# Choosing the pairs of a product-key look-up in two halves of four heads, in every node tile

## The chip, the cores and the metric

The kernel runs on one core of a Trainium2 chip, in float32 throughout. The time is the device time of one execution in microseconds (us). In the profile, PE is TensorE's matmul, PEld its weight load, DVE is VectorE, ACT is ScalarE, POOL is GpSimd and SP is SyncE. L555 means line 555 of the kernel.

## The reference, cut to what matters

A graph network layer runs over 1250 nodes and 21250 edges. Behind it comes a feed-forward layer with product keys, and this is what the change is about. Per node and head, two score vectors of 256 are cut to their 8 best, the 64 sums of pairs are cut to their 8 best again, and these 8 index a table of 65536 rows for both `w_down` and `w_up`:

```python
s1t, i1 = lax.top_k(s1, TOP_K)
s2t, i2 = lax.top_k(s2, TOP_K)
all_scores = (s1t[..., :, None] + s2t[..., None, :]).reshape(-1, N_HEADS, TOP_K * TOP_K)
all_idx = (i1[..., :, None] * N_KEYS + i2[..., None, :]).reshape(-1, N_HEADS, TOP_K * TOP_K)
scores, best = lax.top_k(all_scores, TOP_K)
indices = jnp.take_along_axis(all_idx, best, axis=-1)
w_d = w_down[indices]
w_u = w_up[indices]
inner = jnp.einsum('bd,bhkd->bhk', x, w_d)
vals = jax.nn.relu(inner) * jax.nn.softmax(scores, axis=-1)
out = jnp.einsum('bhk,bhkd->bd', vals, w_u)
```

## The kernel before, in words

The nodes are padded to 1280 and cut into 10 tiles of 128. A first stage (to about 1000 us) works on tables and edges and is not touched. The second stage goes tile by tile. A tile has 8 heads of 8 picks, so 64 picks; a group is the 8 picks of one head, `h` = 0 to 7. Tiles 0, 1, 8 and 9 are written out, tiles 2 to 7 are three rounds of a loop with two tiles each (`run_tiles`), in which waits are on register values. Every engine has its own queue in program order, with waits on semaphores written by hand.

For each pick j of tile t:

- GpSimd gathers 128 rows of 4 KB (`w_down` and `w_up` side by side) into slot `j % 24` of a ring (L555). It waits until TensorE has used the slot's last contents. As 64 is not a multiple of 24, slot 0 was last used by pick 48 of the tile before.
- VectorE multiplies the down half with the normalised node and the pick's probability and sums it (L834, the inner product).
- ScalarE makes a diagonal matrix of the result, after ReLU (L681), in one of 8 slots.
- TensorE multiplies the diagonal with the up half and adds it to the output (L967; two matmul records for each pick).

Among the groups of tile t stands the work for later tiles. In order, behind VectorE's group h:

- h = 1 to 4: the look-up of two heads of tile t+1 (`look_up_head`, L740 and L744: the 8 best and their places), which waits for TensorE's scores (L913). The scores wait for ScalarE's copy of the queries (L603), and these for TensorE's queries (L901).
- parts of the graph layer's node work for tile t+2: among them mish at h = 3 (L702), node_y at h = 4 (L709 to L715, which waits for the product with W4, L858), node_x2 at h = 6.
- h = 5: `finish`, the choice of pairs for tile t+1 and all eight heads (L761 to L788). It is a chain of 11 linked steps; L781 writes the indices and adds 1 to `f_idx`, then VectorE waits for `f_e`, ScalarE's exponentials (`exps`, L621), and L785 to L788 make the probabilities.

ScalarE's own queue at h = 4 is: copies of the queries of heads 6 and 7 (L603), `keep_x2` (L617), `node_h` (L590, which waits for TensorE's transposes of mish), then the eight diagonals of group 4. At h = 6 stand one part of the node work, `exps` and the diagonals of group 6. TensorE, at h = 4, does the transposes, the queries and scores of heads 6 and 7 and the product with W4 ahead of the picks of group 4.

Tile 8 has look-ups and a choice but no node work; tile 9 has neither. The choice for tile 0, ahead of the first tile, is already made in two halves.

Of the kernel before, what the change touches and what calls it, by code (L numbers as in the profile page):

```python
# [6 lines left out]
def gnn_peer_kernel(nc, x, src_cols, dst_cols, dst_row, ea_t, W1, b1, W2, b2, W3, b3, W4, b4,  # L7
# [22 lines left out]
    HEADS, TOPK = 8, 8  # L30
    HALF = keys_t.shape[0] // 2
    NKEYS = keys_t.shape[1] // HEADS
    PICKS = HEADS * TOPK
# [11 lines left out]
    with ctx:  # L45
# [3 lines left out]
        def sem(name):  # L49
            return ctx.enter_context(nc.semaphore(name))  # L50
# [4 lines left out]
        def static(i):  # L55

            return isinstance(i, int)

        def need(eng, s, value):

            if not isinstance(value, int) or value > 0:
                eng.wait_ge(s, value)

        def wait_alone(eng, s, value):


            need(eng, s, value)
            if not isinstance(value, int):
                eng.sem_inc(passed, 1)
# [320 lines left out]
        f_m, f_top, f_fin, f_e, f_idx = (sem(n) for n in ("f_m", "f_top", "f_fin", "f_e", "f_idx"))  # L390
        f_in, f_dg, f_pe, f_o = (sem(n) for n in ("f_in", "f_dg", "f_pe", "f_o"))
        f_m2, f_rc, f_prob, f_xc, f_xr = (sem(n) for n in ("f_m2", "f_rc", "f_prob", "f_xc", "f_xr"))
# [69 lines left out]
        HH = HEADS // 2  # L462
# [11 lines left out]
        def before_in_slot(j):  # L474

            return j - RING if j >= RING else j + RING * (slot_uses(j) - 1) - PICKS
# [18 lines left out]
        def run_tiles(eng, tile):  # L495

            tile(0, 0, True, True)
            tile(1, 0, True, True)
            with eng.Fori(1, NT // 2 - 1) as i:
                tile(0, i, True, True)  # L500
                tile(1, i, True, True)
            tile(0, NT // 2 - 1, True, False)
            tile(1, NT // 2 - 1, False, False)
# [37 lines left out]
        def nodes_pool(pool):  # L541
                def tile(s, i, look, node):
                    t = 2 * i + s
                    wait_alone(pool, f_idx, 1 if static(t) and t == 0 else t + 2)
                    for j in range(PICKS):
                        k = j % RING
                        if static(t) and t == 0 and j == FREE_SLOTS:
                            pool.wait_ge(f_xc, 1)
                            pool.wait_ge(f_xr, 1)
                        if static(t) and t == 0 and j == PICKS // 2:  # L550
                            pool.wait_ge(f_idx, 2)

                        if not static(t) or t * PICKS + j >= RING:
                            wait_alone(pool, f_pe, t * PICKS + before_in_slot(j) + 1)
                        pool.indirect_dma_start(  # L555
                            out=ring[k], out_offset=None, in_=w_du,
                            in_offset=bass.IndirectOffsetOnAxis(ap=idx[:, s, j:j + 1], axis=0),
                            bounds_check=NKEYS * NKEYS - 1, oob_is_err=True).then_inc(f_w[k], 16)
                run_tiles(pool, tile)

        def nodes_act(act):
# [13 lines left out]
                def node_exp(u, w=steady):  # L575
                    act.wait_ge(m_x, u + 1)
                    act.activation(w.MU, w.MX, ACT.Exp).then_inc(m_u, 1)
# [14 lines left out]
                def node_norm(u, m, w=steady):  # L592
                    act.wait_ge(m_mv, 2 * u + m + 1)
                    act.activation(w.lv[:, 0:1], w.mv[:, 1:2], ACT.Ln, bias=eps[0:R, :]).then_inc(m_lv, 1)
                    act.wait_ge(m_lv, 2 * u + m + 1)
                    act.activation(w.lv[:, 1:2], w.lv[:, 0:1], ACT.Exp, scale=-0.5).then_inc(m_rs, 1)


                def look_up_head(tq, h):
                    q = tq * HEADS + h  # L600
                    act.wait_ge(f_q, q + 1)
                    need(act, f_s, 2 * (q - 1))
                    act.activation(qh[:, h % 2, 0:R], q_bank[h % 2][:, 0:R], ACT.Identity,  # L603
                                   bias=bqc[:, h:h + 1]).then_inc(f_qs, 1)

                def transposed(tq):
                    act.wait_ge(f_T, tq + 1)
                    act.activation(xqT[:, :, 0:R], by_chunk(banks[4]), ACT.Copy).then_inc(f_xT, 1)

                def keep_xf(tq, s, w=steady):  # L610
                    act.wait_ge(m_xf, tq + 1)
                    need(act, f_in, (tq - 1) * PICKS)
                    act.activation(xc[:, s, :], w.xf, ACT.Copy).then_inc(f_xc, 1)
# [5 lines left out]
                def exps(n, lo=0, hi=HEADS):  # L619
                    act.wait_ge(f_fin, n * FIN + 2)  # L620
                    act.activation(ex[:, lo:hi], ex[:, lo:hi], ACT.Exp).then_inc(f_e, 1)  # L621

                def node_first(u):
                    node_xn(u)
                    node_agg(u)
# [26 lines left out]
                def tile(s, i, look, node):  # L652
                    t = 2 * i + s
                    for h in range(HEADS):
                        if look and h == 1:
                            transposed(t + 1)
                        if node and h == 1:
                            node_first(t + 2)
                        if look and 1 <= h <= 4:
                            look_up_head(t + 1, 2 * h - 2)  # L660
                            look_up_head(t + 1, 2 * h - 1)
                        if look and h == 2:
                            keep_xf(t + 1, 1 - s)
                        if look and h == 4:
                            keep_x2(t + 1, 1 - s, i + s)
                        if node:
                            if h == 2:
                                node_exp(t + 2)
                            if h == 3:
                                node_log(t + 2)  # L670
                            if h == 4:
                                node_h(t + 2)
                            if h in (6, 7):
                                node_norm(t + 2, h - 6)
                        if look and h == 6:
                            exps(t + 2)
                        for j in range(h * TOPK, (h + 1) * TOPK):
                            act.wait_ge(f_in, t * PICKS + j + 1)
                            if not static(t) or t * PICKS + j >= DSLOTS:
                                act.wait_ge(f_pe, t * PICKS + j - DSLOTS + 1)  # L680
                            act.activation(dg[:, j % DSLOTS, 0:R], ident[0:R, 0:R], ACT.Relu,  # L681
                                           scale=inner[:, s, j:j + 1]).then_inc(f_dg, 1)
                run_tiles(act, tile)

        def nodes_dve(dve):
# [109 lines left out]
                def output(t, s):  # L795
                    dve.wait_ge(f_xr, t + 1)
                    dve.wait_ge(f_pe, (t + 1) * PICKS)
                    dve.tensor_tensor(xr[:, s, :], banks[s][0:R, :], xr[:, s, :], ALU.add).then_inc(f_o, 1)
# [24 lines left out]
                def tile(s, i, look, node):  # L823
                    t = 2 * i + s
                    dve.wait_ge(f_xc, t + 1)
                    dve.wait_ge(f_prob, t + 2)
                    if not static(t) or t >= 2:
                        dve.wait_ge(f_dg, (t - 1) * PICKS)
                    for h in range(HEADS):
                        for k in range(TOPK):  # L830
                            j = h * TOPK + k
                            dve.wait_ge(f_w[j % RING], 16 * (t * slot_uses(j % RING) + j // RING + 1))
                            need(dve, f_in, t * PICKS + j - 1)
                            dve.scalar_tensor_tensor(junk[:, j % 2, :], ring[j % RING][:, 0:D], prob[:, s, h, k:k + 1],  # L834
                                                     xc[:, s, :], ALU.mult, ALU.mult,
                                                     accum_out=inner[:, s, j:j + 1]).then_inc(f_in, 1)
                        if look and 1 <= h <= 4:
                            look_up_head(t + 1, 2 * h - 2)
                            look_up_head(t + 1, 2 * h - 1)
                        if node and h != 5:  # L840
                            NODE_PARTS[h](t + 2)
                        if h == 1 and (not static(t) or t > 0):
                            output(t - 1, 1 - s)
                        if look and h == 5:
                            finish(t + 2, t + 1, 1 - s)
                run_tiles(dve, tile)
                output(NT - 1, 1)

# [425 lines left out]
```

## Time and profile before

| | |
|---|---|
| median of 3 runs | 1982.35 us (1980.65 to 1983.32) |
| the profiled execution's own time | 1983.17 us |
| its span, first to last instruction | 1981.5 us |
| PE, DVE, ACT, POOL busy | 90%, 73%, 55%, 69% of the span |
| mean granted TensorE clock, as a share of full speed | 0.963 |
| L555, 620 of the 640 gathers: busy, idle before | 656.0 us, 330.4 us |
| L967, 1240 records of picks on PE: busy, idle before | 590.7 us, 94.6 us |
| L834, inner products: busy, idle before | 435.8 us, 101.2 us |

Each group of the profile's costliest instructions has its busy time, then the time for which the engine was idle ahead of it and who ended that. Idleness of an engine that isn't on the path costs nothing, so a large figure there is a question and no answer. A timeline row is start, duration, engine, line, operation, and in brackets the idle time before it with its releaser. Durations of neighbours overlap by about 0.1 us, so stretches are measured from start to start.

### The profile page before, as it was taken

Reading aid. Unit: us, or ns where it says so; the run is one execution under the profiler, and the core shown is the slowest. Engines: PE = TensorE matmul, PEld = TensorE weight load, DVE = VectorE, ACT = ScalarE, POOL = GpSimd, SP = SyncE. Lnnn points to the kernel's source line nnn. Section 1 sums busy time; section 2 is a strip of 40 time slices with the busy share of each in tenths; the row PEclk is TensorE's granted clock in tenths of the full one; section 3 lists DMA queues with packets and bytes.
Section 4 is the critical chain, followed back from the end, with each engine's and each line's share of the span. In section 5 each row is a group of like instructions: output and inputs, shape, how many; then the busy total and the mean of one; then the engine's idle time right before and its main releaser. Section 6 shows DMA issues by size and latency. Waiting matters only on the chain.

```text
span 1981.5 us, 26722 instructions
## 1 busy us (share of the span) xinstructions
PE 1779.0 (90%) x5258; PEld 819.1 (41%) x5258; DVE 1440.0 (73%) x3483; ACT 1096.8 (55%) x1779; POOL 1360.1 (69%) x1186
## 2 busy tenths in 40 slices
PE   7869999999999999999869998989798979898887
PEld 3324444444444444444335444445343434444321
DVE  2157888888888888887376878787778777878854
ACT  1168999999999999899213333333233323333322
POOL 2076888888888888886147577767676766676775
PEclk9989999999999999999979999999899989999899
DMA  8396888888888888887259799989898989898997
GB/s 297 125 310 126 168 171 170 167 169 171 170 167 169 169 171 169 168 169 145 47 199 374 292 401 360 406 321 400 341 377 313 404 339 363 318 403 318 385 393 305
DMA packets 176295, 516.71 MB, mean 261 GB/s; under 512 B 21984, under 2 KB 33247, under 8 KB 176065
## 3 DMA queue, kind: packets, MB, share of 16 engines
q0 software_dynamic: 145600, 475.08, 77.2%
q1 hardware_dynamic: 28176, 36.19, 5.2%
q10 hardware_dynamic: 2416, 4.46, 0.6%
q14 instruction: 85, 0.69, 0.1%
q8 instruction: 18, 0.29, 0.1%
HBM read 454.89 MB, written 60.76 MB: 260 GB/s over the span
## 4 chain that ended last, share of the span: by engine, by line
PE 53%; DVE 14%; issue 13%; ACT 7%; DMA 3%; POOL 2%; SPq 1%; DVEq 0%; ACTq 0%; POOLq 0%
PE bank L967 17%; PE bank L1173 15%; PE bank L858 5%; PE bank L1166 4%; ACT wide L1060 4%; PE bank L901 4%; PE bank L913 4%; DVE wide L1089 3%; PE bank L1150 3%; DVE wide L1128 3%; POOL wide L555 2%; DVE wide L834 2%; DMA wide<-in_w_du,w 1%; ACT wide L1071 1%; DMA wide<-in_ea_t 1%
## 5 line engine op out<-in xcount | busy, mean ns | idle before, releaser
L555 POOL DMA_INDIRECT wide<-in_w_du,w x620 | 656.0, 1058 | 330.4 <-issue 145.9
L967 PE MATMUL bank<-wide 128*128 128x512 f32 x1240 | 590.7, 626 | 94.6 <-ACT wide L681 90.9
L1173 PE MATMUL bank<-w,wide 128*128 128x512 f32 x1360 | 621.9, 600 | 0.0
L834 DVE SCALAR_TENSOR_TENSOR wide<-wide,w 128x512 f32<-128x512 f32 x620 | 435.8, 750 | 101.2 <-DMA wide<-in_w_du,w 88.6
L967 PEld LDWEIGHTS bank<-wide 128*128 128x128 f32 x1240 | 238.1, 199 | 435.0 <-issue 235.3
L681 ACT ACTIVATE wide<-ident,w 128x128 f32<-128x128 f32 x640 | 232.4, 397 | 321.2 <-DVE wide L834 310.6
L1173 PEld LDWEIGHTS bank<-w,wide 128*128 128x128 f32 x1360 | 245.8, 191 | 308.4 <-issue 308.2
L1031 POOL DMA_INDIRECT agg_d<-wide x170 | 289.7, 1704 | 68.0 <-issue 27.1
L1017 POOL DMA_INDIRECT wide<-P_d,wide x170 | 205.5, 1209 | 124.6 <-DVE wide L1103 73.8
L1128 DVE SCALAR_TENSOR_TENSOR wide<-wide 128x1024 f32<-128x1024 f32 (+1 forms) x174 | 209.1, 1202 | 62.9 <-ACT wide L1060 62.7
L1057 ACT ACTIVATE wide<-wide 128x1024 f32<-128x1024 f32 (+1 forms) x174 | 179.4, 1031 | 93.0 <-DVE wide L1089 86.4
L1017 POOL DMA_INDIRECT wide<-Q_d,wide x170 | 174.1, 1024 | 52.0 <-issue 52.0
L1060 ACT ACTIVATE wide<-wide,ln 128x1024 f32<-128x1024 f32 (+1 forms) x174 | 194.2, 1116 | 0.0
L1089 DVE TENSOR_TENSOR wide<-bank,b 128x512 f32<-128x512 f32 x170 | 116.9, 688 | 101.8 <-PE bank L1173 101.8
L1066 ACT ACTIVATE wide<-wide 128x1024 f32<-128x1024 f32 (+1 forms) x174 | 177.9, 1023 | 5.0 <-DVE wide L1117 4.9
L1049 ACT ACTIVATE wide<-wide 128x1024 f32<-128x1024 f32 (+1 forms) x174 | 178.7, 1027 | 0.1
L603 ACT ACTIVATE wide<-bank,bqc 128x128 f32<-128x128 f32 x80 | 29.2, 367 | 257.1 <-PE bank L901 256.9
L1150 PE MATMUL bank<-ident,wide 128*128 128x128 f32 x680 | 107.5, 281 | 47.7 <-DVE wide L1128 27.2
L1150 PEld LDWEIGHTS bank<-ident,wide 128*128 128x128 f32 x680 | 78.5, 142 | 164.4 <-DVE wide L1128 67.6
L1117 DVE TENSOR_SCALAR wide<-wide 128x1024 f32<-128x1024 f32 (+1 forms) x174 | 121.6, 699 | 5.1 <-ACT wide L1057 5.0
L740 DVE MAX8 w<-bank 128x8 f32<-128x256 f32 x160 | 60.3, 418 | 89.5 <-PE bank L913 89.5
L1098 DVE TENSOR_TENSOR wide<-wide 128x512 f32<-128x512 f32 x170 | 120.6, 710 | 5.9
(108 smaller groups left out, 1553.8 us busy)
## 6 DMA issues: line engine op xcount, KB each, us to landing
wide<-in_w_du,w POOLq DMA_INDIRECT x620, 7.0
agg_d<-wide POOLq DMA_DIRECT2D x22, 256.0 KB, 10.7
wide<-in_ea_t SPq DMA_DIRECT2D x85, 64.0 KB, 3.3
wide<-in_x SPq DMA_DIRECT2D x20, 256.0 KB, 6.4
wide<-agg_d SPq DMA_DIRECT2D x20, 256.0 KB, 8.0
w1a<-in_W SPq DMA_DIRECT2D x4, 1024.0 KB, 11.0
wide<-P_d,wide POOLq DMA_INDIRECT x170, 4.4
wide<-Q_d,wide POOLq DMA_INDIRECT x170, 3.8
```

Of the source, the lines that this page charges most:

```text
L555: pool.indirect_dma_start(out=ring[k], out_offset=None, in_=w_du, in_offset=bass.IndirectOffsetOnAxis(ap=idx[:, s, j:j + 1], axis=0), boun ...
L681: act.activation(dg[:, j % DSLOTS, 0:R], ident[0:R, 0:R], ACT.Relu, scale=inner[:, s, j:j + 1]).then_inc(f_dg, 1)
L834: dve.scalar_tensor_tensor(junk[:, j % 2, :], ring[j % RING][:, 0:D], prob[:, s, h, k:k + 1], xc[:, s, :], ALU.mult, ALU.mult, accum_out=i ...
L967: pe.matmul(banks[s][0:R, :], dg[:, j % DSLOTS, 0:R], ring[j % RING][:, D:2 * D], start=(j == 0), stop=(j == PICKS - 1)).then_inc(f_pe, 1)
L1017: pool.indirect_dma_start(out=G[:, k, m, :], out_offset=None, in_=table, in_offset=bass.IndirectOffsetOnAxis(ap=gix[:, m, k:k + 1], axis=0 ...
L1031: pool.indirect_dma_start(out=agg_d[t % 2], out_offset=bass.IndirectOffsetOnAxis(ap=six[:, k:k + 1], axis=0), in_=H[:, k, D:2 * D] if plai ...
L1049: act.activation(v, v, ACT.Ln, bias=1.0).then_inc(e_ln, 1)
L1057: act.activation(U[:, p % 2, lo:hi], X[:, p % 4, lo:hi], ACT.Exp).then_inc(e_u, 1)
L1060: act.activation(v, v, ACT.Exp, bias=ln2[0:R, :], scale=-1.0).then_inc(e_r, 1)
L1128: dve.scalar_tensor_tensor(H[:, p % HS, lo:hi], V[:, p % 2, lo:hi], 1.0, X[:, p % 4, lo:hi], ALU.subtract, ALU.mult, reverse0=True).then_i ...
L1150: last = pe.transpose(Tb[t % 2][:, 128 * k:128 * k + R], H[:, t % HS, 128 * k:128 * (k + 1)], ident[0:R, 0:R])
L1173: last = pe.matmul(Wb[t % 2][0:R, :], hT[:, t % 2, k, 0:R], w2[:, k, :], start=(k == 0), stop=(k == KC - 1))
```

## The change

`finish` is called twice for each tile with a successor: behind the fourth group of inner products (h = 3) for heads 0 to 3, and behind the sixth (h = 5) for heads 4 to 7. The semaphores `f_idx`, `f_prob`, `f_e` and `f_fin` so advance twice for each tile and their goals follow. ScalarE has an `exps` for each half, at the start of h = 4 (behind `node_h`) and of h = 6. GpSimd waits for the first half's indices at a tile's start and for the second half's at pick 32.

```diff
         def nodes_pool(pool):
                 def tile(s, i, look, node):
                     t = 2 * i + s
-                    wait_alone(pool, f_idx, 1 if static(t) and t == 0 else t + 2)
+                    wait_alone(pool, f_idx, 2 * t + 1)
                     for j in range(PICKS):
...
-                        if static(t) and t == 0 and j == PICKS // 2:
-                            pool.wait_ge(f_idx, 2)
+                        if j == PICKS // 2:
+                            wait_alone(pool, f_idx, 2 * t + 2)
...
+                        if look and h == 4:
+                            exps(2 * t + 2, 0, HH)
                         if look and h == 6:
-                            exps(t + 2)
+                            exps(2 * t + 3, HH, HEADS)
...
                     dve.wait_ge(f_xc, t + 1)
-                    dve.wait_ge(f_prob, t + 2)
+                    dve.wait_ge(f_prob, 2 * t + 2)
...
+                        if look and h == 3:
+                            finish(2 * t + 2, t + 1, 1 - s, 0, HH)
                         if look and h == 5:
-                            finish(t + 2, t + 1, 1 - s)
+                            finish(2 * t + 3, t + 1, 1 - s, HH, HEADS)
```

## Rows read from the trace of the kernel before

**Rows 1.** The page, part 1: busy time of each engine over the span.

```profile
PE 1779.0 (90%) x5258; PEld 819.1 (41%) x5258; DVE 1440.0 (73%) x3483; ACT 1096.8 (55%) x1779; POOL 1360.1 (69%) x1186
```

**Rows 2.** First gather to next: PE, PEld, DVE, ACT, POOL; clock, DMA share, GB/s.

```profile
1880.30:1965.30 85.00, 73.29 (x140) 21.93 (x138) 49.10 (x130) 25.74 (x64) 65.79 (x63) 1.00 1.00 390
sum 849.90, PE 766.29 PEld 361.61 DVE 642.73 ACT 280.82 POOL 610.03; mean PE 85.14 PEld 40.18 DVE 71.41 ACT 31.20 POOL 67.78
```

**Rows 3.** GpSimd's timeline at the boundaries of tiles 3 and 4, 8 and 9.

```profile
1390.62 1.00 POOL L555 DMA_INDIRECT wide<-in_w_du,w  x1 [0.30 <-issue]
1398.95 1.42 POOL L555 DMA_INDIRECT wide<-in_w_du,w  x1 [7.33 <-PE bank L967]
...
1880.30 1.04 POOL L555 DMA_INDIRECT wide<-in_w_du,w  x1 [0.30 <-PE bank L967]
```

**Rows 4.** The other engines' timelines at tile 3's end of choice and pick 48.

```profile
1393.78 0.23 DVE L781 SCALAR_TENSOR_TENSOR w<-w 128x64 int32<-128x64 f32 x1 [0.15 <-DVE w L780]
...
1394.71 0.75 DVE L834 SCALAR_TENSOR_TENSOR wide<-wide,w 128x512 f32<-128x512 f32 x1
...
1395.50 0.40 ACT L681 ACTIVATE wide<-ident,w 128x128 f32<-128x128 f32 x1 [9.06 <-DVE wide L834]
...
1395.96 16.37 PE L967 MATMUL bank<-wide 128*128 128x512 f32 x32 [6.89 <-ACT wide L681]
```

**Rows 5.** The chain of waits in tile 3: start, us, what.

```profile
1310.71 14.15 PE bank L967 x32
...
1371.70 1.84 PE bank L858 x4
```

**Rows 6.** VectorE's timeline in tile 3, mish to choice.

```profile
1361.75 0.67 DVE L702 SCALAR_TENSOR_TENSOR wide<-wide 128x512 f32<-128x512 f32 x1
...
1370.93 0.76 DVE L740 MAX8 w<-bank 128x8 f32<-128x256 f32 x2 [3.13 <-PE bank L913]
...
1375.44 0.69 DVE L709 TENSOR_TENSOR wide<-bank,wide 128x512 f32<-128x512 f32 x1 [1.49 <-issue]
...
1378.30 0.75 DVE L834 SCALAR_TENSOR_TENSOR wide<-wide,w 128x512 f32<-128x512 f32 x1 [0.38 <-issue]
...
1383.69 0.22 DVE L761 CAST w<-w 128x128 f32<-128x128 uint32 x1
```

**Rows 7.** ScalarE's timeline in tile 3 at h = 4, and L621's min/median/max ns.

```profile
1369.79 0.62 ACT L617 ACTIVATE wide<-wide 128x512 f32<-128x512 f32 x1
1370.31 0.59 ACT L590 ACTIVATE wide<-bank 128x512 f32<-128x512 f32 x1
1370.78 2.44 ACT L681 ACTIVATE wide<-ident,w 128x128 f32<-128x128 f32 x8
...
L621 ACT ACTIVATE w<-w x11: 229/256/257, 1007.9 to 1865.8; 128x64 f32<-128x64 f32 x9, 128x32 f32<-128x32 f32 x2
```

**Rows 8.** VectorE: half in the prologue, whole in tiles 0 and 2.

```profile
1006.45 0.20 DVE L761 CAST w<-w 128x64 f32<-128x64 uint32 x1
...
1012.48 0.54 DVE L719 TENSOR_SCALAR wide<-wide 128x512 f32<-128x512 f32 x1
...
1101.73 0.30 DVE L761 CAST w<-w 128x128 f32<-128x128 uint32 x1
...
1111.09 0.22 DVE L788 TENSOR_TENSOR w<-w 128x64 f32<-128x64 f32 x1
...
1289.15 0.30 DVE L761 CAST w<-w 128x128 f32<-128x128 uint32 x1
...
1299.78 0.23 DVE L788 TENSOR_TENSOR w<-w 128x64 f32<-128x64 f32 x1
```

**Rows 9.** One wide step of the choice by shape, whole and half: busy, mean ns.

```profile
L776 DVE TENSOR_TENSOR wide<-w,iota 128x512 f32<-128x512 uint32 x18 | 12.5, 693 | 2.0
...
L776 DVE TENSOR_TENSOR wide<-w,iota 128x256 f32<-128x256 uint32 x4 | 1.7, 426 | 0.1
```

**Rows 10.** The chain of waits at a turn of the loop: start, us, what.

```profile
1409.78 4.37 issue
```

## Prediction

> **What bounds the kernel now.** I read the busy shares first: TensorE is busy for 90% of the span, GpSimd and VectorE for 69% and 73% [rows 1]. That is an average over two stages, and the change touches only the second one, the ten node tiles, so I went on to the stretches from one tile's first gather to the next. Nine of them last 849.9 us. Eight of these hold a choice of pairs with node work beside it. In the last stretch, which holds neither, the 64 gathers alone set the pace: 85.0 us, with the DMA engines at a share of 1.00. The mean of the nine is 94.4 us, and TensorE's mean busy time in one stretch is 85.14 us [rows 2]. So gathers and TensorE each need about 85 us of a period of some 95, and the reader is to see that something makes both wait about 10 us in every tile.
>
> The GpSimd timeline shows where: 64 gathers follow one another at about 1.3 us, then there is a hole of 7.33 us ahead of the first gather of the next tile [rows 3]. Is it the indices that the gather waits for, as the code's wait on f_idx suggests? The indices are written by L781 at 1393.78, and the gather starts at 1398.95 [rows 3, 4], 5 us later. What ends last is the other wait: slot 0 of the ring was last used by pick 48 of the tile before, because 64 picks don't divide by 24 slots. VectorE takes pick 48 at 1394.71, right behind the whole choice; ScalarE turns it into a diagonal at 1395.50, TensorE starts on it at 1395.96 after 6.89 us of idleness, and needs two matmuls for it [rows 4]. So the hole belongs to the choice of pairs as a block of VectorE time between groups 5 and 6, not to the late indices.
>
> The chain of waits says what leads up to that block. From 1310.71 it runs on TensorE (16 picks in 14.15 us) to 1371.70, the scores of heads 6 and 7 and W4 [rows 5], and then passes to VectorE. VectorE at h = 4 waits 3.13 us for these scores, then 1.49 us for W4 [rows 6]. These two waits are the slack into which a first half, put ahead of them, could go. I call N the end of ScalarE's copy node_h (L590: 1370.31 + 0.59 = 1370.90) [rows 7]; N is set by TensorE, ahead of anything the change moves. Today pick 48 starts at 1394.71, which is N + 23.81.
>
> **The change, GpSimd.** The wait on f_idx at a tile's start is satisfied earlier. That is worth nothing, since the wait for pick 48 ends later, as above. The new wait at j = 32 is for indices written over 30 gathers before it (more than 40 us at 1.3 us each); what it costs is one queue step, below the 0.30 us between two gathers [rows 3], and the hole of 7 us takes it. Nothing.
>
> **The change, VectorE: size of a half.** The prologue already has halves in unrolled code: 1006.45 to 1012.48, 6.03 us. A whole choice takes 1101.73 to 1111.31, less the 0.1 us by which neighbours overlap, 9.5 us in an unrolled tile, and 1289.15 to 1299.98, 10.8 us, in the loop [rows 8]. The 1.3 us more in the loop belong to the eleven linked waits on register values, and a half has eleven of them too. So a half costs 6.03 in the unrolled tiles 0 and 1, and 6.03 + 1.3 = 7.3 us in the loop (tiles 2 to 7). Bounds for the loop: 6.03 if the links cost nothing, 7.6 by the slowest whole, tile 3's, which takes 11.02 us (1383.69 to 1394.71, [rows 4, 6]) and so 1.5 more than the unrolled one. Two halves cost 14.6 us where one whole costs 10.8: halving the width of the wide operations takes them only from 693 to 426 ns [rows 9]. A table in the Trainium skill, VectorE: DVE Perf Modes, section on the TRN2 errata, has a fixed term of 58 cycles at 0.96 GHz for an operation, that is an estimate of 0.33 us at 256 elements, and the section asks for operations of at least 512 elements; by that table a half would be 0.7 us cheaper and the time 5.6 us less. The rows above decide, at 426 ns.
>
> **The change, VectorE: the first half.** It starts behind mish of h = 3, at 1362.4 (L702 at 1361.75) [rows 6], and reaches its wait for f_e 6.4 us later, at 1368.8. Who answers this wait? ScalarE's exps is now at h = 4, and in ScalarE's queue it stands behind the two look-up copies of heads 6 and 7, keep_x2 (L617) and node_h (L590). The look-up copies wait for TensorE's queries, which wait for the last pick of group 3. The next activation after node_h starts at 1370.78 [rows 7]; that is now exps, which takes 0.26 us (the median of its eleven instances, [rows 7]). So VectorE stands still from 1368.8 to about 1371.1 and then has 0.8 us of sum, reciprocal and product left: the first half ends at about N + 1.0 = 1371.9. What is queued behind that wait on VectorE are the eight inner products of group 4, which today run during the wait for the scores. They now come after it. The slack of 3.13 us is thus taken by the exps wait instead of being filled with work.
>
> **The sum up to pick 48.** New: 1.0 to the end of the first half, 8 inner products 5.39 (1378.30 to 1383.69, [rows 6]), the look-up of two heads 3.0 (1370.93 to 1375.44 less 1.49 of waiting), node_y and the 8 inner products of group 5 8.25 (1375.44 to 1383.69), the second half 7.3. That is N + 24.9, and with W4 long done there is no wait in it. Old: 0.03 + 3.0 + 1.5 of waiting for W4 + 8.25 + 11.02 = N + 23.8. The 11.02 is this tile's own choice; the other five in the loop have 10.8, as tile 2 in [rows 8]. Difference with 10.8: 1.0 + 5.39 + 7.3 - 0.03 - 1.5 - 10.8 = +1.3 us, rounded down. In the unrolled tiles: 1.0 + 5.39 + 6.03 - 1.5 - 9.5 = +1.4 us. So a tile gets longer by 1.3 to 1.4 us, although the second block is 3.5 us shorter than the whole one was.
>
> **Who follows pick 48.** Group 6, x2, group 7 on VectorE and then TensorE's run of the next tile start from it, as does the next gather; all shift by the same amount. TensorE itself has cover: the first diagonal of group 4 is there by 1373.2, ahead of the end of W4 at 1375.2; it then waits about 2 us before group 5, and is done with it by 1393, ahead of pick 48 at 1396. ScalarE's second exps is at the place of the old one. Tiles 0 to 7: 2 x 1.4 + 6 x 1.3 = 10.6 us. Tile 8 has a choice but no node work; its boundary has no hole, the gather of tile 9 following at 1880.30 after 0.30 us [rows 3], so VectorE has time there, and I cost it at nothing. Tile 9 has no choice. The profiled run had 1983.17 us with a span of 1981.5, so it becomes 1993.8; the median before is 0.8 lower, so I predict 1993.0.
>
> **Rivals.** First, faster: the halves do what they seem to. If exps is answered by the time the half asks for it, the first half costs VectorE 7.3 us from 1362.4, the look-up begins at 1375.1 without a wait, and pick 48 comes at 1362.4 + 7.3 + 5.39 + 3.0 + 8.25 + 7.3 = 1393.6, 1.1 us earlier than 1394.71; over eight tiles about 9 us, 1973. For it speaks that 4.6 us of VectorE's waits lie just ahead [rows 6]; against it that node_h ends 8.5 us behind mish [rows 6, 7] and the half asks after 6.4. It also needs ScalarE to get there sooner, which only a later mish would do, so it decides at a mish more than 2 us later than now. Chance 0.12. Second, the hole really is the wait for indices: then gathers would run through, at most 849.9 - 9 x 85.0 = 85 us less, more likely 60, as TensorE needs its 85 too [rows 2]: 1920. The 5 us between indices and gather speak against it. Chance 0.03. Third, no change: the links cost nothing, the half is 6.03, and a tile gains or loses 0.1: 1983 to 1987, chance 0.13. Fourth, slower still: the longer loop body brings further stalls of fetching code. At the loop's turn VectorE stands for 4.37 us in "issue" [rows 10]; one such stall more in each of three rounds is 13 us, in each tile 26: 2006 to 2019. It decides if the doubled choice pushes code over what is fetched ahead. Chance 0.12. TensorE's slower pace after idleness (16 picks took 16.37 us behind the hole against 14.15, [rows 4, 5]) could also come ahead of group 5 with its new 2 us wait, but 2.2 us more there still end by 1395, ahead of pick 48.
>
> **How the numbers follow.** The forecast holds 0.60, with 1987 to 2000 as its own range: the half between 6.03 and 7.6 us, and the exps wait answered up to half a microsecond sooner or later. The 80% range goes down into the case without change and up to the first step of the fourth: 1980 to 2007. A measurement of this kernel can tell about 0.2%, 4 us. Faster by more: 0.16, the first two and a little of the third; within: 0.15; slower: 0.69.
>
> **What would show it.** Right: in the loop, L785 of the first half starts some 0.2 us behind node_h's end, with 2 to 3 us of VectorE idleness ahead of it; L740 at h = 4 has no wait; the second half takes about 7.3 us; pick 48 comes 24.9 us after N; the holes before a tile's first gather stay at 7 to 12 us. Wrong: the hole shrinks, the wait for f_e isn't there, or new idleness in "issue" shows up on VectorE inside a tile. My forecast falls if node_h ends less than 6 us after mish in the changed kernel.

## The result, and the profile after

The changed kernel is slower by about a third to half a percent: 1989.06 us median of 6 runs (1986.38 to 1993.05) against 1982.42 us, ratio 1.0037, 95% interval 1.0026 to 1.0049. Timed again beside an experiment (e9 below) it had 1991.79 us and 1.0052 (1.0036 to 1.0068). The forecast was 1993.0 us, 10.6 us more than before; the two timings say 6.6 and 11.2 us.

The profiled execution is the fastest of the six (1986.38 us), with a span of 1984.8 us, 3.3 more than before. From the first gather to the last it took 5.2 us more; its first gather came 2.5 us earlier (1010.38, before 1012.90), in a stage that the change doesn't touch. Page parts 1 and 5 of the changed kernel: busy time and instructions; then busy, mean ns, and idle before with its releaser. The line numbers behind the edits have moved: L785 is L787 now, L740 is L742, L834 is L836, L967 is L971.

```profile
PE 1783.6 (90%) x5258; PEld 820.4 (41%) x5258; DVE 1459.0 (74%) x3618; ACT 1106.0 (56%) x1788; POOL 1364.0 (69%) x1186
...
L971 PE MATMUL bank<-wide 128*128 128x512 f32 x1240 | 597.4, 632 | 94.0 <-ACT wide L683 90.1
```

Against [rows 1], VectorE has 135 instructions and 19.0 us more of work: eleven choices of which two were halves have become twenty halves, 9 x 15 instructions. TensorE's instructions are the same in number, and the picks took 597.4 us instead of 590.7.

VectorE's timeline in tile 3, from mish on, the counterpart of [rows 6]: start, us, operation, idle before and releaser.

```profile
1361.78 0.68 DVE L704 SCALAR_TENSOR_TENSOR wide<-wide 128x512 f32<-128x512 f32 x1
1362.37 0.19 DVE L763 CAST w<-w 128x64 f32<-128x64 uint32 x1
...
1369.00 0.19 DVE L783 SCALAR_TENSOR_TENSOR w<-w 128x32 int32<-128x32 f32 x1
1370.85 0.19 DVE L787 TENSOR_REDUCE w<-w 128x4 f32<-128x32 f32 x1 [1.66 <-ACT w L621]
...
1371.51 0.75 DVE L836 SCALAR_TENSOR_TENSOR wide<-wide,w 128x512 f32<-128x512 f32 x1
...
1376.89 0.76 DVE L742 MAX8 w<-bank 128x8 f32<-128x256 f32 x2
...
1379.83 0.67 DVE L711 TENSOR_TENSOR wide<-bank,wide 128x512 f32<-128x512 f32 x1
...
1387.69 0.27 DVE L763 CAST w<-w 128x64 f32<-128x64 uint32 x1
...
1395.21 0.75 DVE L836 SCALAR_TENSOR_TENSOR wide<-wide,w 128x512 f32<-128x512 f32 x1
```

ScalarE's timeline beside it, the counterpart of [rows 7]:

```profile
1369.60 0.62 ACT L617 ACTIVATE wide<-wide 128x512 f32<-128x512 f32 x1
1370.11 0.59 ACT L590 ACTIVATE wide<-bank 128x512 f32<-128x512 f32 x1
1370.59 0.23 ACT L621 ACTIVATE w<-w 128x32 f32<-128x32 f32 x1
```

The two are to be read together. The first half writes its indices at 1369.00 and is then ready for its sum of exponentials. ScalarE gets to them at 1370.59, right behind node_h. VectorE stands for 1.66 us. The 3.13 us of waiting at the look-up of [rows 6] are gone (L742 has no idle time), and so are the 1.49 us ahead of node_y; yet pick 48 starts at 1395.21, where it was at 1394.71. In the whole trace eight such waits, one in each of tiles 0 to 7, make 16.8 us. The list of waits of the changed kernel has them as: us in total, times, longest.

```profile
DVE w L787 <- ACT w L621: 16.8, 8, 3.1
```

GpSimd's timeline at the boundary to tile 4, and TensorE's, the counterparts of [rows 3, 4]. The hole is still there and 0.2 us longer:

```profile
1390.90 1.00 POOL L555 DMA_INDIRECT wide<-in_w_du,w  x1 [0.30 <-issue]
1399.45 1.42 POOL L555 DMA_INDIRECT wide<-in_w_du,w  x1 [7.56 <-PE bank L971]
```

```profile
1383.55 6.28 PE L971 MATMUL bank<-wide 128*128 128x512 f32 x14 [1.55 <-ACT wide L683]
...
1396.46 3.78 PE L971 MATMUL bank<-wide 128*128 128x512 f32 x4 [5.77 <-ACT wide L683]
```

TensorE's 6.89 us of idleness ahead of pick 48 have become 1.55 us ahead of group 5 and 5.77 us ahead of pick 48: 7.3 us in two pieces.

### The profile page after: what moved, and what is told of

It is laid out like the page before. It is cut to its first block, busy times and chain, and to the rows that moved or that the text cites. A ratio compares the mean times of both kernels' runs of the same rounds, so it can differ in the third digit from the quotient of the medians.

```text
span 1984.8 us, 27040 instructions
## 1 busy us (share of the span) xinstructions
PE 1783.6 (90%) x5258; PEld 820.4 (41%) x5258; DVE 1459.0 (74%) x3618; ACT 1106.0 (56%) x1788; POOL 1364.0 (69%) x1186
## 4 chain that ended last, share of the span: by engine, by line
PE 51%; DVE 15%; issue 14%; ACT 8%; DMA 4%; POOL 2%; SPq 1%; DVEq 0%; ACTq 0%; POOLq 0%
PE bank L971 17%; PE bank L1177 15%; PE bank L1170 4%; ACT wide L1064 4%; PE bank L862 4%; PE bank L905 4%; DVE wide L1093 3%; PE bank L1154 3%; DVE wide L1132 3%; DMA wide<-in_w_du,w 3%; DVE wide L836 3%; PE bank L917 2%; POOL wide L555 2%; ACT wide L1075 1%; DMA wide<-in_ea_t 1%
## 5 line engine op out<-in xcount | busy, mean ns | idle before, releaser
L971 PE MATMUL bank<-wide 128*128 128x512 f32 x1240 | 597.4, 632 | 94.0 <-ACT wide L683 90.1
L836 DVE SCALAR_TENSOR_TENSOR wide<-wide,w 128x512 f32<-128x512 f32 x620 | 435.1, 750 | 97.4 <-DMA wide<-in_w_du,w 86.3
L971 PEld LDWEIGHTS bank<-wide 128*128 128x128 f32 x1240 | 240.1, 201 | 439.3 <-issue 231.0
L683 ACT ACTIVATE wide<-ident,w 128x128 f32<-128x128 f32 x640 | 239.4, 399 | 326.1 <-DVE wide L836 312.0
L1100 DVE TENSOR_TENSOR wide<-bank,wide 128x512 f32<-128x512 f32 x170 | 115.8, 681 | 8.6 <-DMA wide<-Q_d,wide 7.8
## 6 DMA issues: line engine op xcount, KB each, us to landing
w1a<-in_W SPq DMA_DIRECT2D x4, 1024.0 KB, 10.6
```

Source lines behind the costliest of these rows:

```text
L971: pe.matmul(banks[s][0:R, :], dg[:, j % DSLOTS, 0:R], ring[j % RING][:, D:2 * D], start=(j == 0), stop=(j == PICKS - 1)).then_inc(f_pe, 1)
```

## The experiments

Each was timed beside the kernel before. In the table, "PE waits" is TensorE's waiting for the diagonals of the picks from 1000 to 1980 us of the trace, from each kernel's own list of waits.

| kernel | median us | ratio to before (95%) | PE waits, us |
|---|---|---|---|
| before | 1980 to 1982 | 1 | 90.9 |
| changed | 1989.06 | 1.0037 (1.0026 to 1.0049) | 90.3 |
| e1 exps early | 1971.52 | 0.9947 (0.9930 to 0.9964) | 76.2 |
| e2 first half at 2, exps early | 1952.93 | 0.9860 (0.9844 to 0.9877) | 65.2 |
| e3 both halves at 5 | 2009.74 | 1.0136 (1.0119 to 1.0153) | 117.5 |
| e4 gathers wait for both | 1999.29 | 1.0088 (1.0071 to 1.0105) | |
| e5 the same from tile 1 | 1992.84 | 1.0052 (1.0036 to 1.0067) | |
| e6 second half at 6 | 1984.87 | 1.0019 (1.0010 to 1.0029) | 99.6 |
| e7 second half in the next tile | 1916.23 | 0.9667 (0.9651 to 0.9684) | 37.5 |
| e8 as e7, first half at 3 | 1918.99 | 0.9689 (0.9667 to 0.9711) | 42.8 |
| e9 changed, again | 1991.79 | 1.0052 (1.0036 to 1.0068) | |
| e10 e5, again | 1991.35 | 1.0053 (1.0038 to 1.0068) | |

One stretch of each tile accounts for the time wherever the second half stands behind group 5: from the end of ScalarE's node_h to VectorE's start on pick 48. Summed over tiles 0 to 7 it is 184.3 us before and 192.6 in the changed kernel, 175.0 in e1, 156.2 in e2 and 212.7 in e3. Against before these are +8.3, -9.3, -28.1 and +28.4 us, and the medians moved by +6.6 (in the other timing +11.2), -10.3, -28.9 and +27.9. The column of PE waits alone doesn't tell the changed kernel from the one before: in its trace TensorE waited no longer, and was busy for 4.6 us more.

**e1: is it the wait for the exponentials?**

```diff
+                        if look and h == 4:
+                            exps(2 * t + 2, 0, HH)
                         if look and 1 <= h <= 4:
                             look_up_head(t + 1, 2 * h - 2)
                             look_up_head(t + 1, 2 * h - 1)
...
-                        if look and h == 4:
-                            exps(2 * t + 2, 0, HH)
```

> The changed kernel with one edit: ScalarE's exps for the first half stands at the start of h = 4 ahead of the copies of the queries of heads 6 and 7, instead of behind node_h. Theory A (the first half's wait for its exponentials, 3.07 us in tiles 0 and 1 and 1.66 to 1.90 us in tiles 2 to 7 of the changed kernel's trace, is what stands in place of the old slack): the wait goes, the first half takes 6.1 us unrolled and 7.5 us in the loop, and the look-up of heads 6 and 7 still finds its scores ready, so all of it is gained: 2 x 3.07 + 3 x 1.66 + 3 x 1.90 = 16.8 us, 1989 - 17 = 1972 us, faster than the kernel before. Rival B (the doubled steps alone cost the time, the wait only covers one that comes next, for the scores of heads 6 and 7): 1987 to 1990 us, with a wait of 1.5 to 3 us at L740 of h = 4 in place of the one removed.

Measured: 1971.52 us, 17.5 us below the changed kernel's 1989.06 and 10 below the kernel before. VectorE's timeline in tile 3 of e1 has no idle time ahead of L787 and, against rival B, none ahead of L742 either:

```profile
1363.12 0.19 DVE L783 SCALAR_TENSOR_TENSOR w<-w 128x32 int32<-128x32 f32 x1
1363.23 0.18 DVE L787 TENSOR_REDUCE w<-w 128x4 f32<-128x32 f32 x1
...
1369.27 0.76 DVE L742 MAX8 w<-bank 128x8 f32<-128x256 f32 x2
```

So the wait cost its full length. One line's place in ScalarE's queue decides between slower and faster than before.

**e2: is a half cheap where waits follow it?**

```diff
-                        if look and h == 3:
+                        if look and h == 2:
                             finish(2 * t + 2, t + 1, 1 - s, 0, HH)
```

and on ScalarE the exps of the first half at the start of h = 3, ahead of the look-up copies.

> The changed kernel with the first half behind group 2 (heads 0 to 3 are looked up by then) and its exps at the start of h = 3, ahead of the copies of the queries of heads 4 and 5. Theory A (what a half costs depends on the waits of VectorE that come behind it): behind group 2 lie the waits for the scores at h = 3 (2.4 us) and h = 4 (3.1 us) and for W4 (1.5 us), 7.0 us together, so the first half of 6.1 to 7.5 us is nearly free, pick 48 comes 2.5 to 3 us earlier than in the kernel before, and with eight tiles the time is 1960 to 1964 us. Rival B (doubled steps cost their own time wherever they stand): about 4 us more work in each loop tile, 1985 us or more. Rival C (the later mish holds up TensorE's transposes at h = 4): node_h ends later behind mish-bound transposes and half the gain goes, 1970 to 1975 us.

Measured: 1952.93 us, below even theory A's 1960 to 1964. The mechanism is theory A's, its size was too small: from node_h's end to pick 48 a tile needs 3.5 us less than before instead of 2.5 to 3, for between groups 5 and 6 there is now only a half, in the loop 7.5 us where the whole was 10.8. VectorE's waits for scores, from the lists of waits over the same stretch (before, changed, e2, in this order; one line from each kernel's list):

```profile
DVE w L740 <- PE bank L913: 85.1, 31, 5.1
```

```profile
DVE w L742 <- PE bank L917: 55.9, 23, 4.0
```

```profile
DVE w L742 <- PE bank L917: 39.5, 14, 4.0
```

The first half behind group 2 takes 45.6 us out of these waits, the one behind group 3 took 29.2. Of rival C a little is seen: TensorE waited 2.5 us in five tiles for mish (of the seven tiles' stretch from 1100 to 1800 us), not half the gain.

**e3: what does splitting cost by itself?**

```diff
-                        if look and h == 3:
-                            finish(2 * t + 2, t + 1, 1 - s, 0, HH)
...
+                        if look and h == 5:
+                            finish(2 * t + 2, t + 1, 1 - s, 0, HH)
                         if look and h == 5:
                             finish(2 * t + 3, t + 1, 1 - s, HH, HEADS)
```

with both exps at h = 6.

> The changed kernel with both halves one behind the other behind group 5, where the whole choice stood, and both exps at h = 6: the split alone, without any move. Theory A (a VectorE block between groups 5 and 6 counts in full in tiles 0 to 7): two halves take 2 x 7.5 = 15.0 us against 10.8 in the loop and 2 x 6.1 = 12.2 against 9.5 unrolled, so 6 x 4.2 + 2 x 2.7 = 30 us more than the kernel before: 2012 us, if TensorE keeps its clock. Rival B (the doubled steps are mostly hidden, and what cost time was the wait for the exponentials): less than 10 us more, 1985 to 1992 us.

Measured: 2009.74 us, 28 us above before, for an expected 30. A microsecond more of VectorE between groups 5 and 6 costs a microsecond.

**e4, e5, e9, e10: do early indices let the gathers start early?**

```diff
-                    wait_alone(pool, f_idx, 2 * t + 1)
+                    wait_alone(pool, f_idx, 2 * t + 2)
```

> The changed kernel, but GpSimd's first gather of a tile waits for the second half's indices as well, as in the kernel before the gather waited for all. Theory A (the hole ahead of a tile's first gather is set by TensorE's use of pick 48, which comes 4 to 5 us behind the indices): no difference, 1987 to 1991 us, holes of 7 to 12 us as they are. Rival B (indices that come early do let gathers start early in some tiles): 3 us or more above the changed kernel, with longer holes.

Measured: 1999.29 us, 10 above the changed kernel, as rival B had it. But the trace of e4 has its first gather at 1034.53, 24 us later than the changed kernel's 1010.38; the edit held up the very first tile as well. Part of that was made good within tile 0, which took 90.4 us to the next first gather instead of 103.0. From the first gather of tile 1 to that of tile 9 e4 took 773.1 us (1124.95 to 1898.05) and the changed kernel 771.1 (1113.37 to 1884.51). So e4 asked two questions at once, and e5 asks one:

```diff
-                    wait_alone(pool, f_idx, 2 * t + 1)
+                    wait_alone(pool, f_idx, 1 if static(t) and t == 0 else 2 * t + 2)
```

> As e4, but tile 0 keeps its old wait for the first half only. In e4 the very first gather had to wait for both halves of the prologue too (it came at 1034.53 instead of 1010.38), which is a delay of the edit's own making. Theory A (the hole is set by pick 48): without it the time is that of the changed kernel, 1986 to 1991 us. Rival B (the indices that come early matter in the loop): the 10 us of e4 stay, 1996 us or more.

Measured: 1992.84 us, between the two theories' numbers, and not timed beside the changed kernel. e9 and e10 are the pair once more, side by side.

> The changed kernel as it is, beside e10 on the same chip and in five rounds, as the pair e5 and changed kernel lie 4 us apart and were timed in different calls. Expected by both theories: 1986 to 1992 us, a ratio to the kernel before of 1.003 to 1.005.

> e5 again, beside e9. Theory A (the hole ahead of a tile's first gather is set by pick 48, so indices that come early are worth nothing): within 3 us of e9. Rival B (they are worth some 4 us, as e5 against the changed kernel seems to say): 3 us or more above e9, with intervals that don't overlap.

Measured: 1991.79 and 1991.35 us. Rival B falls: that the first half's indices are there early is worth nothing that can be measured.

**e6: does the hole cost anything by itself?**

```diff
-                        if look and h == 5:
+                        if look and h == 6:
                             finish(2 * t + 3, t + 1, 1 - s, HH, HEADS)
```

with its exps at h = 7.

> The changed kernel with the second half behind group 6 instead of group 5 (its exps at h = 7); the first half stays behind group 3 with its wait. The picks 48 to 55, which free the ring's slots 0 to 7, are then worked on ahead of the second half, so the next tile's first gather can start some 7 us earlier. Theory A (VectorE's block costs time by leaving TensorE without diagonals, wherever it stands in this part of the tile; the hole only follows from it): the hole shrinks to 0 to 4 us or moves behind the eighth gather, but the block is now x2 and half in one, 4.1 + 7.5 us, and the time stays within 5 us of the changed kernel, 1984 to 1994 us. Rival B (the hole itself sets the period): up to 7 us less in each of eight tiles, 1935 to 1950 us.

Measured: 1984.87 us, 4 us below the changed kernel's first timing, within theory A's band and far from rival B. GpSimd's timeline at the start of tile 4 of e6 shows the hole cut in two, one piece ahead of the first gather and one ahead of the ninth, whose slot waits for pick 56; TensorE's shows its idleness in one piece:

```profile
1398.05 1.00 POOL L555 DMA_INDIRECT wide<-in_w_du,w  x1 [5.16 <-PE bank L971]
...
1414.15 1.47 POOL L555 DMA_INDIRECT wide<-in_w_du,w  x1 [5.78 <-PE bank L971]
```

```profile
1411.20 4.39 PE L971 MATMUL bank<-wide 128*128 128x512 f32 x5 [8.06 <-ACT wide L683]
```

The gathers followed where the block went, and the time hardly moved. The hole is a consequence of VectorE's block. Its two pieces are together longer (10.9 us) than the changed kernel's hole (7.6), so e6 doesn't say what a hole would cost by itself.

**e7 and e8: no block between groups 5 and 6 at all.** On VectorE:

```diff
-                    dve.wait_ge(f_prob, 2 * t + 2)
+                    dve.wait_ge(f_prob, 2 * t + 1)
...
                     for h in range(HEADS):
+                        if h == HH:
+                            dve.wait_ge(f_prob, 2 * t + 2)
...
+                        if h == 0 and (not static(t) or t > 0):
+                            finish(2 * t + 1, t, s, HH, HEADS)
...
-                        if look and h == 5:
-                            finish(2 * t + 3, t + 1, 1 - s, HH, HEADS)
```

with the matching exps at the start of h = 1, and the first half as in e2 (e7) or behind group 3 with early exps (e8).

> As e2 (first half behind group 2, its exps at the start of h = 3), with the second half behind group 0 of the next tile, its exps at the start of h = 1, and VectorE waiting for its probabilities ahead of group 4. Theory A (a half is cheap where VectorE waits anyway): at a tile's start VectorE waits for gathers, about 7 us in a tile, so the second half is mostly covered, nothing stands between groups 5 and 6, the hole goes to 0 to 3 us, and the period comes near the 86 us of gathers and the 85 us of TensorE: 1900 to 1920 us. Rival B (TensorE runs without a stop from group 7 to group 5, so a block at group 0 costs there what it saves): 1945 us or more.

> As e7, but the first half behind group 3, where the change has it, with its exps at the start of h = 4 ahead of the look-up copies. Theory A: behind group 3 only 4.6 us of VectorE's waits are left to cover a half of 7.5 us, where behind group 2 there were 7.0, so each tile that TensorE or VectorE bounds is up to 2 us longer than in e7: 0 to 16 us above e7. Rival B (with no block between groups 5 and 6 the gathers alone set the pace): the same as e7 within 4 us.

Measured: 1916.23 us for e7 and 1918.99 us for e8, intervals 0.9651 to 0.9684 and 0.9667 to 0.9711. e7 beats both kernels, by 3.3% the one before. Its stretch of tile 3 (first gather to first gather: PE, PEld, DVE, ACT, POOL, then clock, DMA share and GB/s) and GpSimd's boundary to tile 4:

```profile
1284.04:1371.27 87.23, 85.12 (x265) 41.80 (x265) 75.99 (x247) 33.51 (x88) 66.23 (x65) 1.00 1.02 406
```

```profile
1368.43 1.04 POOL L555 DMA_INDIRECT wide<-in_w_du,w  x1 [0.30 <-issue]
1371.27 1.52 POOL L555 DMA_INDIRECT wide<-in_w_du,w  x1 [1.80 <-PE bank L973]
```

87.23 us, where TensorE needs 85.1 [rows 2]. The 85.0 us of the last stretch in [rows 2] run from the last tile's first gather to its last, 63 steps; a whole tile of 64 steps would take an estimated 86.3 us at that pace. TensorE and the gathers are now nearly always at work. Theory A's reason, that the second half takes the place of waits for gathers, is only partly borne out. VectorE still waited 79.4 us for gathers in e7, after 82.7 in e2, which has the same first half, and 88.6 before. What shrank more from e2 to e7 are two other waits: for the scores, from 39.5 to 26.4 us, and at L696 (part of the node work behind group 1) for a product of TensorE's, from 19.2 to 4.9. That place follows directly on the new one of the second half, behind group 0. TensorE also kept a higher clock in e7: mean granted clock 0.978 against 0.963 before, and 1762.7 us busy against 1779.0 for the same instructions. What share of the gain this is was not separated.

Between e7 and e8 lie 2.8 us with overlapping intervals, so they don't tell theory A (0 to 16) from rival B (within 4).

## Why the prediction was right or wrong

**Right: the hole is set by pick 48.** It was the step with the most at stake. The first gather of tile 4 starts 4.24 us behind VectorE's start on pick 48 in both kernels (1394.71 to 1398.95, 1395.21 to 1399.45). e10 beside e9 shows that the wait on the indices can be put back for nothing, e6 that the hole follows the block.

**Right: what replaces the slack.** The step was that the wait for the exponentials takes the 3.13 us instead of filling them. It said VectorE stands from 1368.8 to 1371.1, 2.3 us. Measured were 1.66 us in tile 3, and the half ended 0.8 us behind node_h (at 1371.51, where group 4 begins; node_h ended at 1370.70), not 1.0. So the mechanism holds, while the 2 to 3 us of idleness named as its sign were missed on both sides: 1.66 to 1.90 in the loop, 3.07 unrolled. e1 is the direct proof of the mechanism.

**Right, a little small: the half.** Forecast 7.3 us in the loop and 6.03 unrolled; measured 7.5 (1387.69 to 1395.21) and 6.03 to 6.04. The halved wide step took 428 ns over 40 instances in the changed kernel, as the row before had said. By the VectorE row of the table in the Trainium skill, VectorE: DVE Perf Modes, section on the TRN2 errata, it would be an estimate of 0.33 us; the measurement decides, and the section itself calls that row too low. The section's advice to tile by 512 elements or more is what e3 bears out here: 28 us for cutting nine choices into halves.

**Missed in size: the stretch between the halves.** The term "8 inner products 5.39, look-up 3.0, node_y and group 5 8.25" made 16.64 us. It took 16.18 (1371.51 to 1387.69): inner products 5.38, look-up 2.94 (1376.89 to 1379.83), node_y with group 5 7.86 (1379.83 to 1387.69). The 8.25 had come from a tile in which the inner products began with 0.38 us of idleness behind node_y [rows 6], and I took it as work. In sum node_h's end to pick 48 is 24.5 us instead of the forecast 24.9; over the eight tiles the stretches add up to 192.6 us, against 184.3 before, so 8.3 us where the sum had 10.6.

**Not in the sum: the rest of the tile.** From pick 48 to the next node_h the change moves nothing, and the forecast took it as equal. In the two profiled executions it was 1.9 us shorter in total, mostly in the two tiles in which TensorE had run the picks of group 3 slowly before (below). Tile 8, costed at nothing, is equal as far as tile 9's first gather (93.5 us from pick 48 of tile 7 in both). The last tile's gathers, which the forecast left at 85.0 us, took 83.5, and 83.3 in e9; no run here shows why. First to last gather took 957.65 us against 952.42, 5.2 us more. That the two timings say 6.6 and 11.2 us is no sign of two different effects: the intervals of their ratios overlap. The profiled execution of e9 is 6.0 us longer than the first one of the changed kernel; 3.25 us of that lie ahead of the first gather, and 2.8 between the gathers, with a slow group 3 in two tiles.

**The rivals.** "The halves do what they seem to" (1973) didn't happen to the changed kernel, but e1 is that rival come true: 1971.5. The prediction said that only a later mish would let ScalarE be in time; that was wrong, since moving the exps ahead of the look-up copies does it. "The hole is the wait for indices" (1920) is refuted as a mechanism, though e7 shows that as many us were to be had by taking the block away: 1916. "No change" wanted a half of 6.03 us in the loop; it took 7.5. "The longer loop body": VectorE's stops at the loop's two turns were 4.87 and 5.28 us and are 5.16 and 5.13, so they didn't grow, and among the node tiles' rows there is no other idleness of VectorE in "issue" of half a microsecond or more. TensorE's new wait ahead of group 5 was forecast at 2 us and was 1.55. The forecast that holes stay at 7 to 12 us missed one tile, tile 2 with 5.83; it had 3.55 before.

Two readings in the prediction were loose, without weight for its sum. Of the eight stretches with a choice of pairs only seven have node work beside it, as tile 8 has none. And the 85.0 us of the last stretch cover 63 steps from gather to gather and not 64.

VectorE's timeline at the loop's first turn, kernel before and changed kernel:

```profile
1414.64 0.75 DVE L834 SCALAR_TENSOR_TENSOR wide<-wide,w 128x512 f32<-128x512 f32 x1 [4.87 <-issue]
```

```profile
1415.44 0.75 DVE L836 SCALAR_TENSOR_TENSOR wide<-wide,w 128x512 f32<-128x512 f32 x1 [5.16 <-issue]
```

## What to carry to other kernels

A block of work is worth moving only to a place where its engine waits anyway, and what must be checked is every engine that answers inside the block: here a 0.23 us activation stood behind four others, two of which waited for TensorE, and turned a gain of 10 us into a loss of 7. Splitting has its own price (28 us here), so it pays only if each part is hidden. And a hole on the engine that seems to bound the kernel may only follow another engine's block; e6 moved the hole without moving the time, e7 removed the block and took 3.3% off.

## What was not expected of the hardware

TensorE fell to a lower clock after very short idleness, in some tiles and not in others. In the kernel before, ahead of group 3, TensorE idled 0.46 us in tile 3 and took 7.13 us for the group's 16 matmuls; in tile 2 it idled 0.74 us and took 8.83 us. The length of the gap doesn't decide it: in tile 4 of the same trace TensorE idled 0.76 us and took 7.13 us, and in tile 5 of e9 it idled 0.46 us and took 8.83 us. TensorE's timelines of tiles 3, 2 and 4 and of tile 5 in e9, then the windows over group 3 of tiles 3 and 2 (us, PE, PEld, DVE, ACT, POOL, then the granted clock):

```profile
1360.05 7.13 PE L967 MATMUL bank<-wide 128*128 128x512 f32 x16 [0.46 <-ACT wide L681]
...
1264.16 8.83 PE L967 MATMUL bank<-wide 128*128 128x512 f32 x16 [0.74 <-ACT wide L681]
...
1461.23 7.13 PE L967 MATMUL bank<-wide 128*128 128x512 f32 x16 [0.76 <-ACT wide L681]
```

```profile
1561.74 8.83 PE L971 MATMUL bank<-wide 128*128 128x512 f32 x16 [0.46 <-ACT wide L683]
```

```profile
1360.00:1367.00 7.00, 6.95 (x16) 3.10 (x17) 7.00 (x21) 2.03 (x7) 5.47 (x6) 1.00 1.01 396
...
1264.20:1268.00 3.80, 3.80 (x5) 1.62 (x6) 3.80 (x13) 1.95 (x7) 2.98 (x3) 0.55 1.02 407
1268.00:1272.80 4.80, 4.80 (x12) 2.04 (x11) 3.63 (x12) 0.00 (x0) 3.79 (x4) 1.00 1.02 405
```

The clock was near its lower level of 1.2 GHz (0.55 of full speed) for the first 3.8 us and back at 2.4 GHz after that, so the group took 1.7 us longer. The traces of the kernel before and of e9 have two such tiles each, that of the first timing of the changed kernel none. What decides whether a tile gets it is open.

The other one is that the same eleven linked steps took 9.5 us in unrolled tiles and 10.8 us in the loop [rows 8], and a half 6.03 against 7.5 us, 0.12 to 0.14 us for each step. The waits of the steps are on register values in the loop and on constants in the unrolled tiles; that they are the reason is likely, but no run changes them alone.
